# Products of probabilities and values: two key tiles back to back in every second step, instead of one in each

### What does this kernel compute?

```python
scores = jnp.einsum('brknd,bkmd->brknm', q5, k) / scale
scores = jnp.where(causal, scores, jnp.float32(-jnp.inf))
p = jax.nn.softmax(scores, axis=-1)
s = jnp.einsum('brknm,bkmd->brknd', p, v)
```

### What was edited?

In an even step n of 2 or more, slot 1 now holds the products of steps n - 2 and n - 1, one after the other; in an odd step it holds none. In step 0 of a batch the last two products of the batch before are issued, and after the last batch its last two. The number of probability buffers gets a name and stays three; the waits stay those of a ring of three. The rest of the diff writes that name for the number 3.

```diff
+PROBS = 3
+assert UNIT_STEPS % 2 == 0 and STEPS % PROBS == 0
...
                         if slot == PV_SLOT:
-                            if n:
+                            if n and n % 2 == 0:
+                                times_v(b, par, n - 2)
                                 times_v(b, par, n - 1)
-                            elif not first:
+                            elif n == 0 and not first:
+                                times_v(b - 1, 1 - par, STEPS - 2)
                                 times_v(b - 1, 1 - par, STEPS - 1)
...
             every_batch(pe, batch)
+            times_v(NB - 1, 1, STEPS - 2)
             times_v(NB - 1, 1, STEPS - 1)
...
-                if head == 0 and not (isinstance(b, int) and b == 0 and n < 3):
-                    act.wait_ge(pv_done, b * STEPS + n - 2)
+                if head == 0 and not (isinstance(b, int) and b == 0 and n < PROBS):
+                    act.wait_ge(pv_done, b * STEPS + n - PROBS + 1)
                 act.wait_ge(scores, b * STEPS * NKV + i + 1)
-                act.activation(prob[:, n % 3, head, q0:CHUNK], ps_t[:, i % RING, q0:CHUNK], ACT.Exp,
+                act.activation(prob[:, n % PROBS, head, q0:CHUNK], ps_t[:, i % RING, q0:CHUNK], ACT.Exp,
                                scale=DH ** -0.5).then_inc(exped, 1)
```

More of the change, by code:

```diff
@@ L237, in attention_ffn @@
         masked = sb("masked", [P, 2, NKV, P], BF16)
-        prob = sb("prob", [P, 3, NKV, CHUNK])
+        prob = sb("prob", [P, PROBS, NKV, CHUNK])
         w8_sb = prob[:, 0].bitcast(I32).rearrange("p (h n) w -> p h (n w)", h=HALVES)
@@ L586, in times_v @@
                 for j in range(NKV):
-                    last = pe.matmul(ps_o[VW * j:VW * (j + 1), q0:CHUNK], vst[par][:, kt, j], prob[:, n % 3, j, q0:CHUNK],
+                    last = pe.matmul(ps_o[VW * j:VW * (j + 1), q0:CHUNK], vst[par][:, kt, j], prob[:, n % PROBS, j, q0:CHUNK],
                                      start=kt == 0, stop=kt == 4 * c + 3)
@@ L1146, in mask @@
                 wait_apart(pool, exped, (b * STEPS + n + 1) * NKV)
-                block_ = prob[:, n % 3, :, q0:q0 + P]
+                block_ = prob[:, n % PROBS, :, q0:q0 + P]
                 pool.affine_select(out=block_, in_=block_, compare_op=ALU.is_ge, fill=0.0, base=0,
```

### What did one profiled run look like?

The page is one execution under the profiler, slowest core; times in us unless marked ns, Lnnn a source line. Parts: engine busy times, 40 slices in busy tenths (PEclk is TensorE's granted clock), DMA queues, the critical chain, the costliest instruction groups (busy, mean ns, idle before and its releaser), DMA issues.

```text
span 1343.7 us, 30854 instructions
## 1 busy us (share of the span) xinstructions
PE 1165.1 (87%) x7460; PEld 506.6 (38%) x7460; DVE 1055.5 (79%) x3829; ACT 919.3 (68%) x2138; POOL 417.9 (31%) x628
## 2 busy tenths in 40 slices
PE   5599979997999798997999798997999799986552
PEld 2123424542354333542354233443454235323342
DVE  5688768886988786886988696887888698933895
ACT  4057758685778676685768566785868576874785
POOL 2012521433223411352134321352144221211774
PEclk9579989998999898998999898998999899998776
DMA  3631643015030603024210503033302521000033
GB/s 102 149 49 64 186 72 47 5 30 103 11 41 3 107 26 51 2 58 75 36 16 14 95 27 50 3 76 57 50 2 38 96 31 20 2 2 1 32 106 112
DMA packets 44306, 68.78 MB, mean 51 GB/s; under 512 B 8672, under 2 KB 25824, under 8 KB 44128
## 3 DMA queue, kind: packets, MB, share of 16 engines
q1 hardware_dynamic: 44128, 66.74, 25.6%
HBM read 41.81 MB, written 24.12 MB: 49 GB/s over the span
## 4 chain that ended last, share of the span: by engine, by line
PE 64%; DMA 11%; DVE 8%; issue 7%; ACT 4%; POOL 3%; SPq 2%; DVEq 0%; ACTq 0%; POOLq 0%
PE ps_o L587 19%; PE ps_m L555 16%; PE ps_t L569 16%; DMA qst<-scratch 7%; PE ps_j L531 4%; DVE maxes L931 3%; DMA scratch<-parts 3%; PE ps_j L503 2%; DVE masked L937 2%; PE ps_j L498 2%; ACT prob L753 2%; PE ps_j L518 2%; SPq L408 1%; PE ps_j L492 1%; PE ps_j L525 1%
## 5 line engine op out<-in xcount | busy, mean ns | idle before, releaser
L753 ACT ACTIVATE prob<-ps_t 128x512 f32<-128x512 f32 (+3 forms) x1536 | 689.3, 496 | 322.7 <-PE ps_t L569 315.5
L931 DVE TENSOR_REDUCE maxes<-ps_m 128x1 f32<-128x512 f32 (+3 forms) x1152 | 628.9, 568 | 89.7 <-PE ps_m L555 82.6
L555 PE MATMUL ps_m<-kst,qst 96*128 96x512 bf16 (+3 forms) x1536 | 463.5, 342 | 75.5 <-DMA qst<-scratch 66.7
L569 PE MATMUL ps_t<-qst,kst 99*128 99x512 bf16 (+3 forms) x1536 | 489.3, 335 | 13.7 <-issue 7.1
L1148 POOL TENSOR_SCALAR_AFFINE_SELECT prob<-prob 128x512 f32<-128x512 f32 x256 | 162.6, 635 | 662.2 <-ACT prob L753 662.2
L587 PE MATMUL ps_o<-prob,vst 128*32 128x512 f32 (+3 forms) x3072 | 336.7, 511 | 1.8 <-ACT o_sb L762 1.2
L937 DVE CUSTOM_DVE_ANT_0 masked<-ps_m,causal 128x128 bf16<-128x128 f32 x1024 | 267.4, 283 | 80.6 <-PE ps_m L555 63.7
L555 PEld LDWEIGHTS ps_m<-kst,qst 96*128 96x128 bf16 x1536 | 143.9, 100 | 342.5 <-issue 131.8
L569 PEld LDWEIGHTS ps_t<-qst,kst 99*128 99x128 bf16 x1536 | 149.6, 99 | 203.1 <-ACT prob L753 120.4
L587 PEld LDWEIGHTS ps_o<-prob,vst 128*32 128x32 f32 x3072 | 61.5, 109 | 128.2 <-issue 87.8
L937 DVE DVE_READ_ACCUMULATOR2_ANT maxes<- 128x1 f32 x1024 | 84.7, 83 | 0.4
(11 more groups left out here) (124 smaller groups left out, 895.4 us busy)
## 6 DMA issues: line engine op xcount, KB each, us to landing
qst<-scratch SPq DMA_DIRECT2D x90, 256.0 KB, 8.6
scratch<-parts SPq DMA_DIRECT2D x15, 768.0 KB, 3.4
rows<-in_L_attn_x_dram SPq DMA_DIRECT2D x8, 1024.0 KB, 8.2
kst<-scratch SPq DMA_DIRECT2D x48, 128.0 KB, 4.2
out_dram<-s_sb SPq DMA_DIRECT2D x4, 1024.0 KB, 4.4
out_dram<-resid SPq DMA_DIRECT2D x4, 1024.0 KB, 4.5
scratch<-parts SPq DMA_DIRECT2D x10, 384.0 KB, 3.6
qst<-scratch SPq DMA_DIRECT2D x12, 128.0 KB, 5.3
```

Of the source, the lines that this page charges most:

```text
L555: last = pe.matmul(ps_m[:, g, n * length:(n + 1) * length], qst[u // 2][0:KROWS, NKV * (u % 2) + j, qt * P:(qt + 1) * P], kst[par][0:KROWS ...
L569: pe.matmul(ps_t[:, i % RING, q0:CHUNK], kst[par][:, head, kt * P:(kt + 1) * P], qst[u // 2][:, NKV * (u % 2) + head, c * CHUNK + q0:(c + ...
L753: act.activation(prob[:, n % 3, head, q0:CHUNK], ps_t[:, i % RING, q0:CHUNK], ACT.Exp, scale=DH ** -0.5).then_inc(exped, 1)
L931: last = dve.tensor_reduce(table[:, :, 1 if diag else 0:(1 if diag else 0) + 1], view[:, :, 0:free_keys], AX.X, ALU.max)
```

### How long did it take before?

| | before |
|---|---|
| time, median of 3 runs | 1343.14 us (1340.66 to 1344.39) |
| span of the profiled execution | 1343.7 us (within the range of the times) |
| TensorE products busy | 1165.1 us, 87% |
| VectorE busy | 1055.5 us, 79% |
| ScalarE busy | 919.3 us, 68% |
| GpSimd busy | 417.9 us, 31% |
| mean granted TensorE clock | 0.921 of full speed |
| products with the values (`ps_o`), TensorE busy | 336.7 us, 3072 instructions |

### What was expected?

The prediction took TensorE to bound the kernel where the change acts: 1343 - 35 for switches removed + 18 given back = 1326 us. It predicted 1327 us, range 1300 to 1360.

### Did it help?

Run time went up by 6.5%.

| | before | after |
|---|---|---|
| time, median | 1341.9 us (1339.14 to 1344.39) | 1430.06 us (1427.03 to 1431.81) |
| ratio | | 1.0651, 95% interval 1.0627 to 1.0676 |
| span of the profiled execution | 1343.7 us | 1428.2 us |
| mean granted TensorE clock | 0.921 | 0.927 |

The kernel is 88 us slower, 0.46 us for each of the 192 pairs. The clock is not the reason: the granted share is no lower than before (0.921 and 0.927).

What follows compares the result with a forecast made beforehand.

Steps and rivals of the forecast that it cites:

- TensorE bounds this stretch: Between 130 and 1150 us: TensorE is busy 951.80 of 1020 us, VectorE 836.96, ScalarE 726.31.
- a switch into the small tiles and out of them: At each value block's edges: 0.09 us lost each way; 192 switches of 0.18 us fall away, 35 us at most.
- the wait of ScalarE inside the pair: Even tiles' product comes one step later, inside the pair, so ScalarE waits about 0.5 us with scores ready.
- the stalls behind it: After the pair, in wide steps with side jobs: rings three deep, so TensorE stalls for a few tenths.
- about half of the gain is given back: Over the whole kernel: ScalarE and VectorE absorb the lumps in idle time on average, so stalls return only 18 us.
- the case named as the strongest way to the other side: In every pair: ring stalls of 0.3 us exceed the switch, 23 us net, time 1366 us; slower had chance 0.30.
- The averages behind it: Per pair, by the 130 to 1150 us rows: idle time about 1.7 us on ScalarE and 1.1 us on VectorE.
- the stretch without products: Between pairs: TensorE issues eight scores in some 3.6 us; ScalarE needs 0.52 us each, VectorE 0.63 us per wide bank.

### Why was the prediction wrong?

**Main cause.** The kernel took 1430.1 us where 1341.9 us stood before and 1327 us were forecast. Two products in one step and none in the next break the even feeding of ScalarE and VectorE, whose rings hold three scores and three banks. With the two products in the same step but apart, and a fourth probability buffer so that no exponential waits for one of them, the kernel still took 1398.7 us against 1342.7 us: 56 us, the largest part of the loss. In that kernel nearly all the new stalls before scores and banks lie in the steps without a product, 60 us where it was 12; in the steps with both products they are 82 us, as before. (Up to 17 of the 56 us may come from ScalarE's read of the finished output, which waits in that kernel for a product that comes two slots later.) The second cause is the wait for the late product, since the first product of the pair comes one step later and only three buffers are there: with a fourth buffer the changed kernel took 1400.8 us instead of 1430.1, and the version with the products apart 1398.7 instead of 1444.6, so the wait costs 29 to 46 us. The third is the gap of 1.9 us without a score or a bank. Putting the products back to back took 36 and 32 us off the switches, but gained 15 us with three buffers (1444.6 to 1430.1) and nothing with four (1398.7 to 1400.8, with overlapping intervals), so the gap took some 21 to 34 us back. From before to after by way of these kernels it is 56 + 46 - 15 = 87 us; the shares depend on the order in which the steps are taken.

**Right: TensorE bounds this stretch, and a switch into the small tiles and out of them costs it time.** Before the change TensorE stood for 100 of 1091 us before scores, banks and jobs. The forecast for the switches was 0.18 us for each pair, 35 us in all. Measured were 0.23 us in the timeline (1.95 us for a pair, 1.09 us for a single block), 32 us less busy time of the value products (336.7 to 304.5) and 31 us fewer stalls at their edges (77 to 46). The Trainium skill (TensorEngine Tiling (Array Packing), Key Properties) says that changing the tiling mode drains TensorE; the gaps of 0.09 us on either side of a block agree with it. They come with the tiles and not with the change from bf16 to f32: in the kernel before, a step from a bf16 bank to an f32 projection over the whole array took 0.21 us (600.72 to 600.93), as between bf16 products.

**Right in kind: where the change would cost.** The forecast named the wait of ScalarE inside the pair and the stalls behind it, with rings of three. Both are in the trace.

**Wrong: the size of what is given back.** The step that failed was that ScalarE and VectorE have idle time on average to absorb the lumps, so that only about half of the gain is given back, 18 us. TensorE's stalls before scores went from 24 to 90 us, before banks from 69 to 110 us and before other jobs from 7 to 16 us: 116 us, six times the forecast, 0.60 us for each pair. Even the case named as the strongest way to the other side had only 0.3 us. No reason was given for the half. The averages behind it, idle time of 1.7 us of ScalarE and 1.1 us of VectorE per pair, were about right (1.6 and 1.1 us up to the last value product) and beside the point: ScalarE's and VectorE's idle time now falls while TensorE runs the pair, when they have no score, no bank or no free buffer, and it can't be used for the burst that follows. There TensorE goes at their pace, for instance a score every 0.49 us where its own pace with a bank between is at most 0.44 us.

**Wrong: the length of the wait.** The wait of ScalarE inside the pair was put at 0.5 us, from rows of a wide stretch with side jobs. Such a place shows 0.59 us, but a narrow one 1.73 us. The median of the 189 waits is 1.3 us; their mean, 325.1 / 189 = 1.7 us, holds nine waits of 7 to 10 us, most of them once per batch, and the kernel before has seven of 7 to 8.5 us, ended by a score. Part of it only takes the place of a wait for scores (315.5 us before, 88.5 after), so the idle time before exponentials grew by 98 us, from 322.7 to 420.7. That a wait in this place reaches TensorE at all is shown by the kernel before with two buffers, where the products stay even and the wait comes in every step: 1476.7 us, 0.35 us for each wait.

**What was underrated.** The forecast did name the stretch without products: eight scores in some 3.6 us, where ScalarE needs 0.52 us for each. But it priced the stalls there at a few tenths, in wide steps with side jobs alone, and let the average idle time of the whole pair pay for them. The step without a product has the same scores and banks to issue in 1.1 us less of TensorE's time, and the rings let it run ahead by three only. After the change TensorE's stalls before scores and banks in these steps were 108 us, where it had been 12.

**Left open.** How the remaining 56 us divide between the two engines is read from the stalls (27 us more before scores, 22 us more before banks, each to within some 10 us), not tried by relieving one of them. Nor was another distribution of the banks tried, with more of them in the step without a product; the change leaves it as it was. Deeper rings of scores and banks were not tried: the two rings, the output and the job bank fill the eight banks that the program allocates.

### What carries over to other kernels?

Before work of the bounding engine is bunched, compare the longest stretch without feeding with what the rings downstream hold in time (here 1.9 us against three exponentials of 0.52 us), and do the same for the stretch without the bunched work, in which the bounding engine has to go at its consumers' pace. Average idle time of a consumer is worth nothing where it lies at the wrong moment. When a producer is delayed, follow each buffer that it frees: one step later with three buffers turned a wait that the profile never showed into one of 1.3 us in the median.

### What was not expected of the hardware?

TensorE's busy time rose by 20 us (1165.1 to 1184.6) though its work had become 32 us cheaper: neighbouring records overlap by 0.16 us, so stalls shorter than that hide in it. Two runs of eight instructions of 512 columns each, issued to the four column groups back to back, take 1.95 us where one alone takes 1.09 us with its switches, so 0.86 us is what the second one adds.
